# Graph layers on one core: TensorE issues z of the pair in front ahead of the neighbour product p

### What is the reference?

```python
# layer 0
deg = jnp.sum(adj, axis=-1, keepdims=True)
agg = jnp.einsum('bij,bjf->bif', adj, x) / jnp.maximum(deg, EPS)
x = _layernorm(x + relu(jnp.concatenate([x, agg], axis=2) @ W.T))
# layer 1; conv(v, W, b), with H = (adj != 0), w = first row of adj:
#   Dn = 1 / (H @ w);  Be = 1 / H.sum(axis=1)
#   Dn * (H @ (Be * (H.T @ (v @ W.T)))) + b
h = layer_norm(relu(conv(x, W1, b1)), gamma, beta)
x = _layernorm(x + (conv(h, W2, b2) + x))
```

### Which lines change?

In each step TensorE issues z of pair c-1, with its waits, ahead of p of pair c, with its own. The other engines' programs are the same.

```diff
                         last = mm(ps_g[:, g * P:(g + 1) * P], edges_be_t[:, g, :], edges_dn_t[:, g, :],
                                   start=True, stop=True)
                     last.then_inc(s_g_ps, 1)
-                if live(i, c):
-
-                    pe.wait_ge(s_adj_lo, nth(i, c))
-                    for g in range(2):
-                        pe.wait_ge(s_yb, nth(i, c, 2, g))
-                        product(ps_y[g][:, 0:D], 1, lambda a, k: adj_t_split[a][:, c % 2, g, :],
-                                lambda b, k: yb[b][:, g, :], added=True).then_inc(s_p_ps, 1)
                 if live(i, c - 1):
 
                     if is_step(i, c, 1):
...
                         last = product(z_banks(i, c - 1)[m // 2][:, (m % 2) * 2 * P:(m % 2 + 1) * 2 * P], KD,
                                        lambda a, k: w1t[a][:, k, m * P:(m + 1) * P], lambda b, k: u_t[b][:, k])
                         last.then_inc(s_z_ps, 1)
+                if live(i, c):
+
+                    pe.wait_ge(s_adj_lo, nth(i, c))
+                    for g in range(2):
+                        pe.wait_ge(s_yb, nth(i, c, 2, g))
+                        product(ps_y[g][:, 0:D], 1, lambda a, k: adj_t_split[a][:, c % 2, g, :],
+                                lambda b, k: yb[b][:, g, :], added=True).then_inc(s_p_ps, 1)
                 if live(i, c - 2) and not is_drain(i, c):
 
                     for g in range(2):
```

### What does the profiler show before the change?

One profiled execution on the slowest core, in us unless ns is written; L12 is line 12 of the kernel. 1 busy time (PEld: TensorE's weight loads), 2 busy tenths in 40 slices (PEclk: granted clock), 3 DMA queues, 4 the chain that ended last, 5 costly groups with the idle time before them and its releaser, 6 DMA issues.

```text
span 453.4 us, 10334 instructions
## 1 busy us (share of the span) xinstructions
PE 432.0 (95%) x3112; PEld 398.9 (88%) x3112; DVE 403.7 (89%) x1355; ACT 295.5 (65%) x715; POOL 209.6 (46%) x302
## 2 busy tenths in 40 slices
PE   2898999999999999999999999999999999999993
PEld 2777999999999999999999999999999999999992
DVE  2599899999999999999999999999999999999775
ACT  2565667666676766667676666767666777766572
POOL 1146444455554445555534555554455555445541
PEclk9999999999999999999999999999999999999998
DMA  7511112121212211131221212122111222210002
GB/s 166 101 48 47 48 48 62 52 66 59 69 46 69 69 44 61 57 69 46 69 69 43 65 55 69 46 69 69 49 60 54 69 51 65 71 48 23 25 26 69
DMA packets 38148, 27.13 MB, mean 60 GB/s; under 512 B 4208, under 2 KB 37616, under 8 KB 38128
## 3 DMA queue, kind: packets, MB, share of 16 engines
q1 hardware_dynamic: 38128, 26.89, 21.3%
HBM read 18.49 MB, written 8.39 MB: 59 GB/s over the span
## 4 chain that ended last, share of the span: by engine, by line
PE 79%; DVE 11%; issue 4%; ACT 2%; DMA 2%; POOL 1%; SPq 0%; DVEq 0%; POOLq 0%
PE bank L774 42%; PE bank L859 17%; PE bank L784 5%; PE bank L838 5%; PE bank L811 2%; PE bank L752 2%; PE bank L867 2%; DMA w_raw<-in_L_gnn_W_dram 2%; DVE picked L529 2%; PE bank L763 1%; PE bank L764 1%; ACT h L415 1%; DVE yb_low L582 1%; DVE stats L563 1%; DVE h_low L577 1%
## 5 line engine op out<-in xcount | busy, mean ns | idle before, releaser
L345 POOL TENSOR_TENSOR rstd<-veps,minus_half 128x2 f32<-128x2 f32 x64 | 44.9, 701 | 130.7 <-DVE veps L572 130.7
L415 ACT ACTIVATE h<-bank,b_col 128x256 f32<-128x256 f32 x128 | 53.5, 469 | 30.0 <-PE bank L774 30.0
L859 PE MATMUL bank<-w2c_high,h_high 128*128 128x258 f32 x256 | 68.4, 294 | 0.3 <-ACT h_high L419 0.3
L277 POOL TENSOR_TENSOR h_sq<-h_sq 128x256 f32<-128x256 f32 x62 | 44.5, 740 | 47.4 <-ACT h_sq L423 47.4
L859 PE MATMUL bank<-w2c_low,h_high 128*128 128x258 f32 x256 | 65.8, 283 | 0.0
L577 DVE TENSOR_TENSOR h_low<-h,h_high 128x512 fp32r<-128x512 f32 x64 | 44.3, 691 | 14.0 <-ACT h_high L419 12.2
L452 ACT ACTIVATE yb_high<-bank 128x256 fp32r<-128x256 f32 x64 | 24.5, 383 | 44.8 <-PE bank L774 44.8
L774 PE MATMUL bank<-u_t_high,w1t_high 128*128 128x256 f32 x256 | 50.7, 280 | 0.0
L774 PE MATMUL bank<-u_t_high,w1t_low 128*128 128x256 f32 x256 | 50.6, 279 | 0.0
L774 PE MATMUL bank<-u_t_low,w1t_high 128*128 128x256 f32 x256 | 50.5, 279 | 0.0
L859 PEld LDWEIGHTS bank<-w2c_high,h_high 128*128 128x128 f32 x256 | 48.7, 190 | 0.5 <-DVE q_sb L588 0.5
(11 more groups left out here) (102 smaller groups left out, 1191.7 us busy)
## 6 DMA issues: line engine op xcount, KB each, us to landing
x_sb<-in_x_dram SPq DMA_DIRECT2D x32, 256.0 KB, 4.5
out_dram<-out_sb SPq DMA_DIRECT2D x32, 256.0 KB, 2.2
adj_sb<-in_adj_dram SPq DMA_DIRECT2D x32, 128.0 KB, 2.1
hub_sb<-in_adj_dram SPq DMA_DIRECT2D x64, 64.0 KB, 4.1
w_raw<-in_L_gnn_W_dram SPq DMA_DIRECT2D x3, 512.0 KB, 4.4
b_rows<-in_L_gnn_b_dram SPq DMA_DIRECT2D x1, 128.0 KB, 4.2
b_col<-in_L_gnn_b_dram SPq DMA_DIRECT2D x1, 2.0 KB, 5.0
gamma_col<-in_L_gnn_gamma_dram SPq DMA_DIRECT2D x1, 2.0 KB, 5.7
```

The lines of the kernel that those rows point to most:

```text
L277: ops.tensor_tensor(h_sq2[:, b], h_sq[:, 2 * b], h_sq[:, 2 * b + 1], ALU.add).then_inc(s_h_sq2, 1)
L345: nc.gpsimd.tensor_tensor(rstd, veps[:, :], minus_half[:, :], ALU.pow).then_inc(s_rstd, 1)
L415: nc.scalar.activation(h[:, m], z_banks(i, c)[b][:, (m % 2) * 2 * P:(m % 2 + 1) * 2 * P], ACT.Relu, bias=b1_col[:, m:m + 1]).then_inc(s_h, 1)
L859: mm(ps_q[g][:, 0:D + 2], h_split[part][:, m, g, :], w2c[other][:, m, :], start=((part, m, other) == (HIGH, 0, HIGH)), stop=((part, m) == ...
```

### How long did it take before?

| what | value |
|---|---|
| time, median of 3 runs | 453.72 us (453.57 to 453.94) |
| profiled execution, its own time | 455.29 us |
| span of its profile | 453.4 us |
| busy TensorE (PE), VectorE (DVE) | 432.0 us (95%), 403.7 us (89%) |
| busy ScalarE (ACT), GpSimd (POOL) | 295.5 us (65%), 209.6 us (46%) |
| chain that ended last | PE 79%, DVE 11% |
| z, p and y products | line L774, a helper that all three share |

### What was expected?

A serial loop of q_sb, z, p, pre1 and VectorE's work was to bound the step: 11.9 + 3.5 = 15.4 us, taken as 15.25, 2.1 us more over 30 steps, about 62 us; 516 us, 8 times in 10 between 508 and 524.

### Faster or slower?

The edit cost 17.5% of the run time.

The kernel after takes 533.3 us (533.12 to 534.05, 4 runs), the kernel before 453.83 us on the same chip: a ratio of 1.1753, 95% interval 1.1733 to 1.1773. It is 79.5 us slower; 62 us were forecast.

A forecast was written before the change was run, and what follows sets the result against it.

The forecast's parts named there:

- the direction: Whole kernel: z ahead of p makes it slower, chance 0.96; faster 0.02, within 0.2% 0.02.
- the ring: Steady step: q_sb, all of z, p of the first graph, then pre1 form one serial chain with VectorE's work; 15.4 us.
- TensorE would stop being the bound: Steady step: TensorE, busy 13.15 of 13.17 us, sets the pace before; after, the serial chain through VectorE does.
- z, p and the signals at 3.52 us: From q_sb to pre1: 2.81 us for z, about 0.60 for p of one graph with tail, about 0.11 for signals.
- VectorE's own leg at 11.9 us: From pre1 to the end of the next q_sb: 12.01 us, of whose 0.33 us idle about 0.1 goes.
- slack: ScalarE and GpSimd: the earlier z gives them slack, worth nothing.
- The discount from 15.4 to 15.25 us: Step sum: less overlap between GpSimd and VectorE gives something back, so 15.25 us is taken instead of 15.4.
- The length of all steps alike: Steady part: one length of 15.25 us, 2.1 us more than 13.17, for the 30 steps in which z waits for q_sb.
- the time might end near 450 us: Strongest other side: q_sb and z find room ahead of VectorE's other work, saving some tenths a step; faster had chance 0.02.

### Why the direction and the ring were right and the size fell short

The main cause. z may only start when VectorE has read q of the pair before its own out of the shared banks (q_sb); before the change TensorE did p in that time, so VectorE found p done when it came to pre1. With z ahead, z's 2.81 us and the product p stand between VectorE's q_sb and its pre1, which is the input of the first layer norm, and VectorE, in order, can do nothing of what follows. It now waits 2.41 us for p in each step, where it waited not at all. The step grew from 13.18 to 15.86 us on average, 2.67 us before rounding, in some 30 steps: 80 us, and 79.5 us were measured. The run that shows it: with only half of z ahead of p the wait fell by 1.40 us, the half's length, to 1.01 us, and the kernel took 494.4 us in place of 533.3 us. VectorE's busy time is 12.38 us a step before and after, and the granted clock is 1.00 in both, so neither more work nor the clock has a part.

Point by point:

- That the loop would run from q_sb through z, p and pre1 and back through VectorE's own work, a ring: right. The timeline after gives its three legs, 0.14, 3.51 and 12.12 us, and they add up to the step. The Trainium skill, PSUM — Partial Sum Buffer, Engine vs sequencer instructions, calls VectorE's queue strictly first in, first out; the trace agrees: for 2.41 us up to 238.61 nothing behind pre1 starts, though x_t_low, the low part of the turned x, does not read p and its input on ScalarE was written by 235.66:

```profile
235.07 0.59 ACT L440 ACTIVATE x_t_high<-bank 128x512 fp32r<-128x512 f32 x1
```

- That TensorE would stop being the bound: right. It is busy for 14.07 of 15.77 us a step where it was busy for 13.15 of 13.16 us, and of the ring it has only z and p of one graph. Its share of the chain that ended last fell from 79% to 14%, which is too low a figure, as the chain counts most of z and p as issue.
- z, p and the signals at 3.52 us, rounded to 3.5: slightly small. From the end of q_sb to pre1 it is 3.65 us: 0.14 us to z's start, 2.89 us of z (2.81 forecast), 0.62 us of p of one graph and the signal.
- VectorE's own leg at 11.9 us, 12.01 us less 0.1 us of idle: the step that failed. The leg is 12.12 us, because its idle time grew and did not shrink. It had 0.33 us of idle, of which some 0.23 us was to be left, as the wait of x1, the output of that layer norm, for its inverse root; that wait is 0.58 us, because the root, which GpSimd makes, takes 1.06 us and not 0.69 us. The prediction put the earlier z at nothing for GpSimd ("slack"), but the earlier z brought h earlier, VectorE began h_low (the low part of h) 0.41 us sooner after pre1, and the root, at the same distance from pre1 as before, now starts inside h_low. With h_low and x_t_low exchanged, so that h_low was over before the root started, the root took 0.69 us, the wait was 0.21 us, and the kernel took 523.3 us. The Trainium skill, SBUF — State Buffer, Who interferes with whom, says that a VectorE instruction with two SBUF inputs contends with a GpSimd instruction that reads SBUF, and that one with at most one SBUF input outside the two-port modes does not; the trace agrees in both: 1.06 us beside h_low, 0.69 us beside x_t_low.
- The discount from 15.4 to 15.25 us for "less overlap between GpSimd and VectorE": its size is near what VectorE's own operations gave back, but not for its reason, so that is luck, and as the sum of the clashes it failed too. The overlap moved and did not shrink. x1 went from 0.73 to 1.56 us (0.83 us lost), shift from 0.48 to 0.19 us and edges from 0.82 to 0.28 us, two operations of VectorE further on (0.83 us won). With GpSimd's sums of squares held back until x1 was written, x1 was 0.74 us, shift 0.44 us and edges 0.82 us, and the time hardly moved, 530.5 us. From start to start, where neighbours overlap a little, the leg without its idle time fell from 11.68 us (12.01 less 0.33) to 11.54 us (12.12 less 0.58). Together with the root's 0.37 us the clashes cost some 0.23 us a step, where 0.15 us was to come back.
- The length of all steps alike: one step in four, at the loop's edge, is 16.08 us and not 15.77 us, 0.08 us a step in the mean; before, it was 13.25 us and not 13.16 us. The extra time lies in VectorE's leg, 12.42 us there (270.17 to the end of q_sb at 282.59), and not in the 3.66 us from q_sb to pre1. Its cause stays open.

The sum: 15.25 us forecast, 0.35 us for the wait of x1 (0.58 for 0.23 us), 0.13 us for the way from q_sb to pre1 (3.65 for 3.52 us), 0.01 us of the discount and 0.03 us of rounding in the forecast give 15.77 us, and the loop's edge 0.09 us more: 15.86 us. The 0.6 us a step, over 30 steps, is the 17 us between 516 and 533.3 us. The range of 508 to 524 us was too narrow for a sum of which the largest term, 12 us of another engine's work, would run in a new alignment.

That the time might end near 450 us, if q_sb and z found room ahead of VectorE's other work, did not come about: the earliest TensorE could have had z, 0.83 us sooner, is worth nothing once VectorE waits for p.

What stays open: with VectorE's sums and picks of adj moved into its wait for p the kernel took 512.1 us, a step of 14.96 us. There z starts when TensorE has g out and q_sb has been read, within 0.14 us of each other, so no run shows how much further VectorE's leg would have to shrink before TensorE's own way from the second h_low to z is the bound alone.

### What carries over to other kernels?

When two products of an in-order engine are exchanged, look not at its own sum, which stays the same, but at who is waiting for each: in this kernel the one whose consumer is the nearly full, in-order VectorE had to go first, above all as the other waits for that same engine. Where there is such a circle of waits, write it down leg by leg; its length is the new step, and it must be compared with the busy time of the first engine. And when another engine's work shifts by some tenths of a microsecond, book no gain from fewer clashes; ask for each short operation on the ring, those of the other engine too, what will run beside it in the new alignment. Work that comes earlier off the ring is not free by that: here the earlier z moved VectorE's h_low onto the root, at 10 us of the kernel.

### What did the runs show of the hardware?

- A clash of GpSimd with VectorE shows here as a longer busy time of the operation, not as a wait. x1 (two operations): 0.73 to 0.74 us alone, 1.56 us beside GpSimd's sums of squares. edges: 0.28 us alone, 0.82 us beside adj_t_low on GpSimd. A pick: 0.28 us alone, 0.56 and 0.81 us beside x_b and adj_t_low. The inverse root on two columns: 0.69 us, and 1.06 us when it starts inside h_low; 0.69 us too when it started 0.25 us ahead of h_low and ran on beside it. So a clash has to be looked for in the mean duration of one group against another alignment.
- The change of TensorE's order left VectorE's busy time at 12.38 us in the windows shown, though three of its groups changed by up to a factor of three. That equality is this case's, not a law: four windows of other steps of the kernel before give 12.18 to 12.46 us, and without GpSimd's sums the same operations got 0.8 us shorter.
